# Top-2 expert rows fetched plainly and summed by VectorE, with the schedule around them re-placed

**Profile.** How to read it: one execution, slowest core, us unless ns; L and a number is a source line. 1 busy time by engine, 2 the same in 40 slices (tenths; PEclk the granted TensorE clock), 3 DMA queues, 4 the chain that set the end, 5 groups by cost and what they waited for, 6 DMA issues and landing times.

```text
span 481.0 us, 8745 instructions
## 1 busy us (share of the span) xinstructions
PE 396.6 (82%) x2333; PEld 306.2 (64%) x2333; DVE 270.4 (56%) x1020; ACT 208.7 (43%) x480; POOL 256.5 (53%) x210
## 2 busy tenths in 40 slices
PE   1989999889987686999575899487985775999995
PEld 1666777856667584757563668356674755797774
DVE  6847573914988333578916529994998420111332
ACT  1433333644664333676232576254663231544330
POOL 0005727300478861478888847500278888820883
PEclk9999999988999777999877999699998675999999
DMA  8994771581358459535964364883167746542433
GB/s 232 226 218 64 183 182 56 139 235 34 108 152 179 96 111 257 155 111 132 252 126 73 45 165 135 193 217 88 57 168 182 173 71 152 106 95 59 76 48 76
DMA packets 94654, 65.29 MB, mean 136 GB/s; under 512 B 6920, under 2 KB 91792, under 8 KB 94608
## 3 DMA queue, kind: packets, MB, share of 16 engines
q1 hardware_dynamic: 76272, 46.84, 38.2%
q0 software_dynamic: 18336, 17.89, 19.6%
HBM read 38.94 MB, written 20.52 MB: 124 GB/s over the span
## 4 chain that ended last, share of the span: by engine, by line
PE 44%; POOL 24%; DVE 13%; issue 10%; DMA 5%; ACT 3%; DVEq 0%; ACTq 0%; POOLq 0%
POOL x_res L1007 15%; PE ps_u L483 12%; PE ps_d L494 12%; POOL xs L995 9%; PE ps_u L398 5%; PE ps_u L464 4%; PE ps_d L408 4%; PE ps_r L431 3%; DVE prod L834 2%; DVE acc L837 2%; DVE stats L696 2%; PE ps_t L388 2%; DVE xn L718 1%; DMA xn<-xn 1%; DMA xg<-xs 1%
## 5 line engine op out<-in xcount | busy, mean ns | idle before, releaser
L1007 POOL DMA_INDIRECT x_res<-ys,slot x96 | 150.9, 1572 | 49.3 <-issue 29.0
L995 POOL DMA_INDIRECT xs<-xn,slot x96 | 94.8, 987 | 116.1 <-DVE slot L784 88.7
L398 PE MATMUL ps_u<-xT,w1s 128*128 128x128 f32 x552 | 80.5, 292 | 14.4 <-issue 11.3
L398 PEld LDWEIGHTS ps_u<-xT,w1s 128*128 128x128 f32 x552 | 74.2, 208 | 16.7 <-issue 13.1
L572 ACT ACTIVATE hT<-ps_u 128x512 f32<-128x512 f32 x72 | 41.7, 580 | 95.3 <-PE ps_d L408 87.4
L464 PE MATMUL ps_u<-xm,mixT 128*128 128x512 f32 x160 | 79.5, 635 | 0.0
L408 PE MATMUL ps_d<-w2s,hT 128*128 x552 | 78.9, 290 | 0.1
L811 DVE SCALAR_TENSOR_TENSOR x_res<-ps_d,w_all,x_res 128x128 f32<-128x128 f32 x128 | 36.0, 344 | 70.5 <-PE ps_d L494 70.1
L408 PEld LDWEIGHTS ps_d<-w2s,hT 128*128 128x128 f32 x552 | 73.1, 206 | 1.9 <-issue 1.9
L494 PEld LDWEIGHTS ps_d<-w2s,hd 128*128 128x128 f32 x512 | 62.0, 192 | 14.4 <-issue 14.3
L483 PE MATMUL ps_u<-xd,w1d 128*128 128x512 f32 x128 | 63.0, 616 | 0.0
(11 more groups left out here) (97 smaller groups left out, 297.6 us busy)
## 6 DMA issues: line engine op xcount, KB each, us to landing
w1s<-in_L_ffn_w_dram SPq DMA_DIRECT2D x138, 128.0 KB, 2.5
ys<-y SPq DMA_DIRECT2D x30, 256.0 KB, 2.5
xg<-xs SPq DMA_DIRECT2D x6, 774.0 KB, 5.5
xg<-xs SPq DMA_DIRECT2D x6, 709.5 KB, 7.6
xn<-xn POOLq DMA_DIRECT2D x6, 512.0 KB, 6.0
xs<-zeros SPq DMA_DIRECT2D x10, 258.0 KB, 7.1
x_res<-in_L_attn_x_dram SPq DMA_DIRECT2D x4, 512.0 KB, 9.3
x_res<-beta_b POOLq DMA_DIRECT2D x4, 512.0 KB, 5.6
```

The lines of the kernel that those rows point to most:

```text
L398: i = pe.matmul(bank[:, c:c + P], w1s[:, G % NW, t, k * P:(k + 1) * P], xT[:, G % 2, t * P:(t + 1) * P], start=True, stop=True)
L995: pool.indirect_dma_start(out=xs[n % 2], out_offset=bass.IndirectOffsetOnAxis(ap=slot[:, n % RING, k, j:j + 1], axis=0), in_=xn[:, n % 2, ...
L1007: pool.indirect_dma_start(out=x_res[:, seq_of(n) * TPS + j, :], out_offset=None, in_=ys[n % 2], in_offset=bass.IndirectOffsetOnAxis(ap=slo ...
```

**Timings so far.**

| what | before |
|---|---|
| time, median of 3 runs | 483.37 us (482.88 to 486.77) |
| profiled execution: its own time | 482.71 us |
| profiled execution: span | 481.0 us |
| TensorE busy | 396.6 us (82%), mean granted clock 0.913 |
| VectorE busy | 270.4 us (56%) |
| GpSimd busy | 256.5 us (53%) |
| ScalarE busy | 208.7 us (43%) |
| chain that ended last | PE 44%, POOL 24%, DVE 13%, issue 10%, DMA 5%, ACT 3% |
| most of POOL in that chain | the fetch of L1007 15%, the scatter of L995 9% |

**Reference program.**

```python
def ffn(x):                                   # x: 4096 tokens x 128
    logits = x @ router_w.T                   # 8 experts
    vals, idx = top_k(logits, 2); weights = softmax(vals)
    h = gelu(einsum('td,edf->etf', x, w1))    # 128 -> 256
    out_all = einsum('etf,efd->etd', h, w2)   # 256 -> 128
    return sum(weights[:, :, None] * take_along_axis(out_all, idx), axis=1)

def mixer(x):                                 # along the 1024 tokens of a sequence
    v = x @ value_W.T
    stacked = stack([v] + [roll(v, -s) for s in (-32, -16, -4, -1, 1, 4, 16, 32)])
    out = sum(stacked * sigmoid(x @ gate_W.T), over the 9 shifts)
    return layernorm(out) * gamma + beta

x = x + 0.5 * ffn(layernorm(x))
x = x + mixer(layernorm(x))
x = x + 0.5 * ffn(layernorm(x))
```

**Patch.** The 16 fetches of a sparse step are plain indirect DMAs into a buffer `g` of their own (two steps deep), first the 8 of the first half of the sequence, then the 8 of the second half; none waits for another. A new VectorE step `comb(n, h)` adds both rows of each token to x, with two additions of 128 x 512 values for each half sequence. The second copy of the normalised rows is made by a ScalarE activation (`copy_again`) in place of a GpSimd DMA. The router's products of a step come at the end of their step in TensorE's order, and their transposes at its start. x_0 is loaded and normalised in halves. The placing tables and the order of VectorE's work are changed throughout: ROUNDS_AT holds 3 dense rounds of step 7 where it held 7, so that LATE holds 13 where it held 9; `places(2)` comes three dense additions later. In MOVES, the last scatter comes after the fetch of step 4 where it came before it.

```diff
-    ROUTE_IN = {1: ((1, 0),), 2: ((1, 1),), 7: ((2, 0),), 9: ((2, 1),)}
-    RANK_IN = {3: 1, 10: 2}
+    ROUTE_IN = {1: ((1, 0),), 2: ((1, 1),), 9: ((2, 0),), 10: ((2, 1),)}
+    RANK_IN = {3: 1, 11: 2}
...
-    ROUNDS_AT = {(6, 2): 1, (6, 4): 1, (6, 5): 1, (6, 6): 1, (6, 8): 1, (6, 10): 1, (6, 11): 1}
-    LOAD_AT = {(1, 2): 2, (2, 8): 3, (3, 7): 4, (4, 11): 5, (5, 9): 6}
-    MOVES = [("to", 1), ("to", 2), ("to", 3), ("beta", 0), ("from", 1), ("beta", 1), ("to", 4), ("from", 2), ("from", 3), ("to", 5), ("beta", 2), ("beta", 3), ("to", 6), ("from", 4), ("from", 5), ("from", 6)]
+    ROUNDS_AT = {(6, 6): 1, (6, 10): 1, (6, 11): 1}
+    LOAD_AT = {(1, 5): 2, (2, 4): 3, (3, 8): 4, (4, 8): 5, (5, 8): 6}
+    MOVES = [("to", 1), ("to", 2), ("to", 3), ("beta", 0), ("from", 1), ("beta", 1), ("to", 4), ("from", 2), ("from", 3), ("to", 5), ("beta", 3), ("beta", 2), ("from", 4), ("to", 6), ("from", 5), ("from", 6)]
...
+        g = sb("g", [P, 2, TOPK, TPS, D])
...
-            load_x(0)
+            sp.dma_start(x_res[:, 0:HT, :], x_tiles[:, 0:HT, :]).then_inc(s_x0[0], 16)
+            sp.dma_start(x_res[:, HT:TPS, :], x_tiles[:, HT:TPS, :]).then_inc(s_x0[1], 16)
...
@@ TensorE @@
                 for q in range(PAIRS):
                     G = pair_of(n, q)
+                    if (n, q) in ROUTE_AT:
+                        turn_norm(*ROUTE_AT[n, q])
                     if q + 2 < PAIRS:
                         turn_rows(G + 2)
...
-                    if (n, q) in ROUTE_AT:
-                        turn_norm(*ROUTE_AT[n, q])
-                        router(*ROUTE_AT[n, q])
...
+                    if (n, q) in ROUTE_AT:
+                        router(*ROUTE_AT[n, q])
                     if (n, q) in RANK_AT:
                         rank(RANK_AT[n, q])
...
@@ ScalarE @@
+            def copy_again(n):
+                act.wait_ge(s_xn, 2 * n + 2)
+                act.activation(xn[:, n % 2, 1, :, 0:D], xn[:, n % 2, 0, :, 0:D], ACT.Copy).then_inc(s_dup, 1)
...
@@ VectorE @@
+            def norm_first():
+                for h in range(2):
+                    tiles = range(h * HT, (h + 1) * HT)
+                    dve.wait_ge(s_x0[h], 16)
+                    mean_var(0, x_seq(0), tiles)
+                    inv_std(0, LN_EPS, slice(h * HT, (h + 1) * HT))
+                    norm_apply(0, x_seq(0), xn[:, 0, 0, :, :], s_xn, tiles)
...
-                dve.wait_ge(s_dup, 16 * n)
                 dve.tensor_scalar(xn[:, n % 2, 1, :, D:W].rearrange("p j a -> p (j a)"), top[:, 5, :], -0.25, 0.25, ALU.mult, ALU.add)
...
+            def comb(n, h):
+                dve.wait_ge(s_gath[n % 2][h], 16 * TOPK * HT * (use_of(n) + 1))
+                w = slice(h * HT, (h + 1) * HT)
+                xt = x_res[:, seq_of(n) * TPS + h * HT:seq_of(n) * TPS + (h + 1) * HT, :]
+                link(dve.tensor_tensor(xt, xt, g[:, n % 2, 0, w, :], ALU.add))
+                dve.tensor_tensor(xt, xt, g[:, n % 2, 1, w, :], ALU.add).then_inc(s_comb, 1)
...
             choose(2)
-            places(2)
             dense_add(10)
             dense_add(11)
             dense_add(12)
+            places(2)
...
             choose(4)
+            comb(1, 0)
+            comb(1, 1)
             norm2(1)
...
             norm(5)
+            comb(2, 0)
+            comb(2, 1)
             norm2(2)
...
+            comb(3, 0)
+            comb(3, 1)
             norm2(3)
...
             out_add(3)
+            comb(4, 0)
+            comb(4, 1)
             norm(7)
             choose(7)
             weigh_all(7)
+            comb(5, 0)
             dense_add(16)
             dense_add(17)
+            comb(5, 1)
...
             dense_add(23)
+            comb(6, 0)
+            comb(6, 1)
...
@@ GpSimd @@
             def scatter(n):
-                pool.wait_ge(s_xn, 2 * n + 2)
-                pool.dma_start(xn[:, n % 2, 1, :, 0:D], xn[:, n % 2, 0, :, 0:D]).then_inc(s_dup, 16)
+                pool.wait_ge(s_dup, n)
                 pool.wait_ge(s_slot, n)
...
             def gather(n):
                 for r in range(NY // 2):
                     pool.wait_ge(s_ystore[r], 16 * n * (PAIRS // NY))
-                for k in range(TOPK):
-                    for c in range(GROUPS):
-                        if k:
-                            pool.wait_ge(s_gath[0][c], 16 * TG * n)
-                        for j in range(c * TG, (c + 1) * TG):
+                if n >= 3:
+                    pool.wait_ge(s_comb, 2 * (n - 2))
+                for h in range(2):
+                    for k in range(TOPK):
+                        for j in range(h * HT, (h + 1) * HT):
                             pool.indirect_dma_start(
-                                out=x_res[:, seq_of(n) * TPS + j, :], out_offset=None, in_=ys[n % 2],
-                                in_offset=bass.IndirectOffsetOnAxis(ap=slot[:, n % RING, k, j:j + 1], axis=0),
-                                compute_op=ALU.add).then_inc(s_gath[k][c], 16)
+                                out=g[:, n % 2, k, j, :], out_offset=None, in_=ys[n % 2],
+                                in_offset=bass.IndirectOffsetOnAxis(ap=slot[:, n % RING, k, j:j + 1], axis=0)).then_inc(s_gath[n % 2][h], 16)
```

More of the change, by code:

```diff
@@ L54, in macaron_program @@
-    RANK_AT = {(1, 7): 3, (2, 7): 4, (4, 0): 5, (5, 2): 6}
-    NORM2_AT = {(1, 2): 0, (2, 9): 1, (4, 0): 2, (4, 10): 3}
+    MIXW_IN = {9: 0, 11: 1, 12: 2}
+    ROUTE_AT = {(1, 4): (3, 0), (1, 5): (3, 1), (2, 5): (4, 0), (2, 6): (4, 1), (3, 11): (5, 0), (4, 0): (5, 1), (5, 2): (6, 0), (5, 3): (6, 1), (6, 1): (7, 0), (6, 3): (7, 1)}
+    RANK_AT = {(1, 6): 3, (2, 7): 4, (4, 1): 5, (5, 4): 6}
+    NORM2_AT = {(1, 2): 0, (2, 10): 1, (4, 0): 2, (4, 10): 3}
     MIXED_AT = {(2, 0): 0, (3, 6): 1, (4, 10): 2, (5, 8): 3}
@@ L64, in macaron_program @@
-    LOAD_AT = {(1, 2): 2, (2, 8): 3, (3, 7): 4, (4, 11): 5, (5, 9): 6}
-    MOVES = [("to", 1), ("to", 2), ("to", 3), ("beta", 0), ("from", 1), ("beta", 1), ("to", 4), ("from", 2), ("from", 3), ("to", 5), ("beta", 2), ("beta", 3), ("to", 6), ("from", 4), ("from", 5), ("from", 6)]
+    UNITS_AT[0] = {(1, 2): 5, (1, 3): 4, (1, 6): 1, (1, 7): 1, (1, 9): 1, (1, 10): 7, (1, 11): 1}
+    UNITS_AT[1] = {(2, 10): 5, (2, 11): 9, (3, 0): 2, (3, 2): 1, (3, 3): 3}
+    UNITS_AT[2] = {(4, 0): 3, (4, 1): 3, (4, 3): 3, (4, 4): 10, (4, 5): 1}
@@ L67, in units_at @@
+    UNITS_AT[3] = {(4, 10): 3, (5, 0): 3, (5, 1): 2, (5, 3): 1, (5, 4): 3, (5, 5): 6, (5, 6): 2}
+    TAIL_TANH_AT = (6, 6)
+    ROUNDS_AT = {(6, 6): 1, (6, 10): 1, (6, 11): 1}
+    LOAD_AT = {(1, 5): 2, (2, 4): 3, (3, 8): 4, (4, 8): 5, (5, 8): 6}
+    MOVES = [("to", 1), ("to", 2), ("to", 3), ("beta", 0), ("from", 1), ("beta", 1), ("to", 4), ("from", 2), ("from", 3), ("to", 5), ("beta", 3), ("beta", 2), ("from", 4), ("to", 6), ("from", 5), ("from", 6)]
     def units_at(n, q):
@@ L183, in macaron_program @@
         s_x = [sem(f"x_in_{b}") for b in range(BATCH)]
+        s_x0 = [sem(f"x_in_0_half_{h}") for h in range(2)]
         s_w, s_rt, s_mixw, s_gb = (sem(f"{k}_in") for k in ("weights", "router", "mix_weights", "gamma_beta"))
@@ L195, in macaron_program @@
         s_scat = [sem(f"rows_scattered_{k}") for k in range(2)]
-        s_gath = [[sem(f"rows_added_{k}_{c}") for c in range(GROUPS)] for k in range(TOPK)]
-        s_dup, s_beta = sem("rows_copied"), [sem(f"beta_added_{b}") for b in range(BATCH)]
+        s_gath = [[sem(f"rows_gathered_{k}_{h}") for h in range(2)] for k in range(2)]
+        s_comb, s_dup, s_beta = sem("combined"), sem("rows_copied"), [sem(f"beta_added_{b}") for b in range(BATCH)]
         s_link = sem("dve_link")
@@ L217, in turn_uses @@
                 for q in range(PAIRS):
+                    if (n, q) in ROUTE_AT:
+                        keys.append(("route", *ROUTE_AT[n, q]))
                     if q + 2 < PAIRS:
@@ L316, in store_y @@
                 if n >= 3 and q == 0:
-                    for c in range(GROUPS):
-                        sp.wait_ge(s_gath[1][c], 16 * TG * (n - 2))
+                    sp.wait_ge(s_comb, 2 * (n - 2))
                 sp.wait_ge(s_yread, G + 2)
@@ L323, in store_out @@
             def store_out(n):
-                for c in range(GROUPS):
-                    sp.wait_ge(s_gath[1][c], 16 * TG * n)
-                    w = slice(seq_of(n) * TPS + c * TG, seq_of(n) * TPS + (c + 1) * TG)
+                for h in range(2):
+                    sp.wait_ge(s_comb, 2 * (n - 1) + h + 1)
+                    w = slice(seq_of(n) * TPS + h * HT, seq_of(n) * TPS + (h + 1) * HT)
                     sp.dma_start(out_tiles[:, w, :], x_res[:, w, :]).then_inc(s_out, 16)
@@ L349, in _ @@
             store_tail(1)
-            sp.wait_ge(s_out, 16 * (GROUPS * (BATCH - 1) + 2))
+            sp.wait_ge(s_out, 16 * 2 * BATCH)
         @block.tensor
@@ L501, in _ @@
             turn_norm(0, 0)
+            dense_up(0)
             turn_norm(0, 1)
-            dense_up(0)
             router(0, 0)
@@ L506, in _ @@
```

(50 more changed lines are left out.)

6 lines of the change are left out of this document (removed).

**After the run.** The kernel now needs 9.8% less time.

The changed kernel took 436.85 us (median of 4 runs, 436.06 to 437.01) against 483.12 us before (4 runs, 482.74 to 486.77): the ratio is 0.9024, with a 95% interval of 0.8979 to 0.9069, that is 46 us or 9.8% less. Some executions of a kernel run at a lower granted clock and take about 2% longer than its fastest one, and with few runs they move its median.

The account below looks back on a forecast made before the run. GpSimd was taken to set the order where the change acts. Gains of 28 (fetches), 5 (copy) and 1.5 us (x_0) less 5 for additions made 29.5 us; less 4 for other limits, the forecast was 458 us, range 442 to 473.

Parts of the forecast that it names:

- The re-placed routing is only a risk: Sparse steps: re-placed routing makes scatters start later, TensorE idles; near 483 us with half the gain kept, 497 with none.
- took 4 us off for other limits: From 290 to 350 us VectorE is busy 50.7 of 60 us; it and TensorE set the pace more often: 4 us off.
- four dense rounds at the end would cost 14 us: Four dense rounds of step 7 move behind the last pair, about 3.5 us each, 14 us paid at the end.
- TensorE's 396.6 us of busy time stay: Whole kernel: TensorE's busy time of 396.6 us is unchanged and sets the pace more often once GpSimd is faster.
- 0.59 us less for each fetch: GpSimd's queue: a plain fetch costs what a scatter costs, 1.26 us spacing against 1.85; 57 us of GpSimd's time in all.
- 28 us of it on the chain, most between 219 and 280 us, less 5 us for the additions: About 47 of 96 fetches on the chain of waits give 28 us, mostly two successive fetch steps; additions cost 5 us.
- 24 additions at 0.61 us, 5 us of it on the path: VectorE: added 128 x 512 additions take 15 us in all; some 5 us stand between a fetch and its waiting norm.
- The copy is worth 5 us: Near 280 us: DMA copy of rows, 6.3 us in the chain, becomes a ScalarE copy near 1.2 us; gain 5 us.
- Halving x_0 gives perhaps 1.5 us: Start of the kernel: loading and normalising x_0 in halves gains perhaps 1.5 us.

**Why the prediction was wrong.**

The forecast was 458 us, 442 to 473 us; the kernel took 436.85 us against 483.12 us. The direction was right, but 25 us less had been forecast and 46 us were measured, and the time lay below the range.

The main cause of the 46 us is the plain fetch together with the orders that were re-placed around it. The plain fetch is the largest single part: 22.6 us by itself in the old orders (459.62 us) and 33 us on top of all the rest (469.76 to 436.85 us). All the rest without it brought 12.4 us, and 23 us on top of it (459.62 to 436.85 us). The rest has parts that need one another. Undoing one part alone in the changed kernel cost 12 to 17 us: 450.05 us with the copy of the rows given back to a GpSimd DMA, 448.98 us with the orders of steps 0 and 1 as they were, 454.24 us with those of steps 2 to 5, and 452.2 us (the mean of the two runs at a clock like the changed kernel's) with the router's products back behind their transposes. These sum to 58 us, and to 46 us with 4 us of a late start taken off three of them, far more than the 23 us that they all add to the fetch form. So they are no separate gains; they depend on one another.

The steps of the prediction, one by one:

- **The re-placed routing is only a risk.** This is the step that failed. The new orders entered the forecast as a way in which it ends slower, with 0 us on the gain's side. Measured, everything but the fetch form is worth 23 us on top of it, where the sum had 6.5 us for the copy and the halved load and took 4 us off for other limits. That is 20 us of the 21 us by which the forecast was too high. Three signs stood in the profile before: 12.2 us of TensorE's waits for the copies ahead of the router products, 8.7 us of VectorE's wait for the second copy of the rows, and the 7.1 us in which TensorE stood behind SyncE's queue. The fear that four dense rounds at the end would cost 14 us was unfounded: the stretch from where the last sparse step begins (its first GELU) to the end holds the same products and became shorter, from 103.7 to 88.8 us, with 5.7 us in which TensorE is not busy in place of 15.3 us.
- **TensorE's 396.6 us of busy time stay.** This failed too. The same products took 380.3 us, 16.3 us less, a third of the gain, as the mean granted clock rose from 0.913 to 0.952. (This cuts the same 46 us another way, and is not to be added to the 23 us.) The traces show the lower level (1.2 GHz, granted clock 0.5) behind pauses of TensorE: in the kernel before it stood from 394.7 to 401.8 us, and the clock was 0.50 from 396.9 to 407.1 us. The profile before had the clock at 0.87 in the very stretch where the fetches were to be shortened, and the sum had no term for it. The Trainium skill says something close in "TensorE: Matmul & The Clock Gate", section "HAM oscillation — how this bites in real kernels": waits for a DMA between groups of products let the array cool, and the next group starts at the low clock. The change as a whole agrees, with 29.4 us less idle time and 45.7 us less span. It is no sure rule here: with the fetch form, ScalarE's copy and the earlier fetch of step 4 together in the old orders, idle time was 2.7 us less than with the fetch form alone and the same products took 8.6 us more.
- **0.59 us less for each fetch.** Right. The spacing fell from 1.85 to 1.25 us.
- **28 us of it on the chain, most between 219 and 280 us, less 5 us for the additions.** The size came out, 22.6 us for the fetch form with its additions against 23, but that is in part luck. TensorE's idle time fell by only 12.6 us, the other 12.3 us of span being products that ran at a higher clock, which had been put at nothing. And only 9.6 us were won where the two fetch steps in a row lie, against 11.7 us in that last stretch, where TensorE no longer stood for the weight loads.
- **24 additions at 0.61 us, 5 us of it on the path.** They took 0.69 us each, 16.6 us in all, slightly more than reckoned, and VectorE waited for fetches ahead of them for 2.6 us. How much of them was on the path wasn't measured.
- **The copy is worth 5 us.** Mis-sized, since only its own duration was counted. VectorE waits for this copy before it writes the slots (the scatter's positions), and it was issued in GpSimd's queue behind the fetches. With the copy given back to GpSimd in the changed kernel VectorE waited 10 us for it at one place and the kernel took 450.05 us, 13 us more, of which up to 4 us may be a late start. In the kernel before, the trace showed 8.7 us of such a wait.
- **Halving x_0 gives perhaps 1.5 us.** The first dense product starts 2 us earlier (9.96 in place of 11.94 us), but VectorE gets the first routing result only 0.3 us earlier (18.4 in place of 18.7 us). It was not tried alone.

That the parts need one another was seen in traces for two pairs. Fetching step 4 before scattering step 6 shortened the last stretch by 12 us also in the old kernel, but there it gave nothing (482.29 us), because VectorE waited 12.5 us more for the copy, issued behind that fetch. And with all else changed but the fetches adding, the scatter of step 6 waited 16 us for the fetch of step 4 ahead of it. Not settled: why the fetch form, ScalarE's copy and the moved fetch together in the old orders took 464.06 us, no less than the fetch form alone at 459.62 us, with a mean clock of 0.934 in place of 0.949. Nor was a run made with only the new places of the dense rounds of step 7 (ROUNDS_AT, TAIL_TANH_AT) undone.

**What to carry to other kernels.**

Engines and queues with a fixed order are one machine: before pricing a changed DMA by its own duration, look at what stands behind it in its queue (here a copy that takes 6 us held up the scatter positions that VectorE writes by 10 us, and stores of the output held the weight loads) and at who waits for that. When a queue is shortened, price the idle time of TensorE that goes with it, and then its clock, from stretches of the same trace at either level. And when several things are late at once, the same part is worth different amounts alone and as the last one added (the plain fetch here 22.6 and 33 us, all the rest 12.4 and 23 us): measure both the part alone and all without it.

**What the runs showed of the hardware.**

- An indirect fetch that adds cost GpSimd 1.54 us and 1.85 us from one to the next, a plain one 0.95 and 1.25 us, for the same 128 rows; some adding ones took 2.2 us (step 4 of the kernel with all but the fetch form). The adding form also moved its bytes in more packets: GpSimd's queue had 17,472 packets for 14.74 MB with adding fetches and 6,720 for 14.74 MB with plain ones, with the same orders. That is 112 more for each of the 96 fetches, and the share of the 16 DMA engines' time was 18.0% against 12.5%.
- A copy of 128 x 1024 values within SBUF took about 6 us from issue to landing as a DMA and 1.05 us as a ScalarE activation.
- Pauses of 1.41 us ahead of two groups of small products were each followed by a stretch at the lower granted clock (0.94 in place of 1.00 over 54 us), with 3.2 us more busy time on top of 2.4 us more idle time. Elsewhere the clock fell behind pauses of 0.84 and 0.78 us in one kernel and stayed at 1.00 behind pauses of up to 0.86 us in another.
- Kernels whose first 20 us are the same can start 4 us apart in the executions that were traced: the second group of 4 products of 512 columns took 3.76 us at 18 us in three kernels and 1.96 us at 16.3 us in the changed one. The record of the granted clock read 1.00 from 8 to 25 us in both, so it does not show this slow start.
